# Loading block numbers into registers once per chunk on TensorE and 16 at a time on VectorE in a graph attention kernel

## The edit

TensorE calls `blocks_of` at the first group of a chunk only, for 32 numbers, in place of once in each group for 4. VectorE calls it at every fourth group of sums, for 16 numbers, in place of once in each group; the number of a group's last tile, whose flush comes in the next group, is kept from one group to the next.

```diff
+BG = 8
+DG = 4
...
             def run_chunk(l):
                 def run(c, scores, soft, plan):
+                    blks = ()
                     for g, _, sums, _ in plan:
                         scores_of = (c, g - 1) if g > 0 and scores else (shift(c, -1), NG - 1) if g == 0 and soft else None
-                        if scores:
-                            blks = blocks_of(pe, l, c, g * GT, GT)
+                        if scores and g % BG == 0:
+                            blks = blocks_of(pe, l, c, g * GT, BG * GT)
                         for k in range(GT):
                             if scores:
-                                z_tile(l, c, g, k, blks[k])
+                                z_tile(l, c, g, k, blks[g % BG * GT + k])
...
             def run_chunk(l):
+                held = [(), None]
+
                 def run(c, scores, soft, plan):
                     for g, before, sums, ahead in plan:
-                        if before and sums:
-                            blks = blocks_of(dve, l, sums[0], sums[1] * GT - 1, GT)
-                        elif sums:
-                            blks = (None,) + blocks_of(dve, l, sums[0], sums[1] * GT, GT - 1)
-                        elif before:
-                            blks = blocks_of(dve, l, before[0], before[1] * GT + GT - 1, 1)
+                        if sums and sums[1] % DG == 0:
+                            held[0] = blocks_of(dve, l, sums[0], sums[1] * GT, DG * GT)
+                        blks = (held[1],)
+                        if sums:
+                            blks += held[0][sums[1] % DG * GT:(sums[1] % DG + 1) * GT]
+                            held[1] = blks[GT]
```

## The computation

```python
def _gatv2(x, src, dst, Wl, bl, Wr, br, att, bias):
    h, c = att.shape
    xl = (x @ Wl + bl).reshape(n, h, c)
    xr = (x @ Wr + br).reshape(n, h, c)
    e = leaky_relu(xl[src] + xr[dst], 0.2)
    s = einsum('ehc,hc->eh', e, att)
    m = segment_max(s, dst, num_segments=n)
    a = exp(s - m[dst])
    alpha = a / segment_sum(a, dst, num_segments=n)[dst]
    out = segment_sum(alpha[:, :, None] * xl[src], dst, num_segments=n)
    return out.reshape(n, h * c) + bias
...
h = lrelu(_gatv2(x, ...l0)); h = lrelu(_gatv2(h, ...l1)); h = lrelu(_gatv2(h, ...l2))
h = lrelu(_gatv2(h, ...l3)) + x
...
x = _layernorm(x + normalized(h) * ln_w + ln_b)
```

## The kernel as it stood

| | |
|---|---|
| time, median of 3 runs | 5140.27 us (5139.43 to 5141.7) |
| the profiled execution | 5139.11 us, span 5137.4 us |
| busy: TensorE matmul / weight load | 4561.0 us (89%) / 3517.5 us (68%) |
| busy: VectorE / ScalarE / GpSimd | 3526.3 us (69%) / 1346.5 us (26%) / 3491.6 us (68%) |
| chain that ended last | PE 76%, POOL 7%, DMA 7%, DVE 5%, issue 4% |

### One profiled run, no edit

One profiled execution on the slowest core, in us unless ns is written; L12 is line 12 of the kernel. 1 busy time (PEld: TensorE's weight loads), 2 busy tenths in 40 slices (PEclk: granted clock), 3 DMA queues, 4 the chain that ended last, 5 costly groups with the idle time before them and its releaser, 6 DMA issues.

```text
span 5137.4 us, 134395 instructions
## 1 busy us (share of the span) xinstructions
PE 4561.0 (89%) x43507; PEld 3517.5 (68%) x43507; DVE 3526.3 (69%) x8385; ACT 1346.5 (26%) x4274; POOL 3491.6 (68%) x3708
## 2 busy tenths in 40 slices
PE   0799999999879999999987999999997688888884
PEld 0277777777547777777745777777775566666663
DVE  5357777777766777777775777777777355555556
ACT  0323333333233332333323333333332111112110
POOL 1577777777577777777757777777774777777771
PEclk9999999999989999999998999999997677777775
DMA  2244444444324444444423444444441333333331
GB/s 38 60 130 127 125 126 126 126 126 126 84 80 132 127 126 126 125 126 126 125 63 103 131 126 124 126 126 126 125 126 43 82 82 80 82 82 82 80 81 37
DMA packets 255131, 538.77 MB, mean 105 GB/s; under 512 B 76622, under 2 KB 107556, under 8 KB 254466
## 3 DMA queue, kind: packets, MB, share of 16 engines
q0 software_dynamic: 146880, 389.63, 29.5%
q1 hardware_dynamic: 107618, 140.55, 9.8%
HBM read 516.78 MB, written 13.98 MB: 103 GB/s over the span
## 4 chain that ended last, share of the span: by engine, by line
PE 76%; POOL 7%; DMA 7%; DVE 5%; issue 4%; SPq 0%; DVEq 0%; ACT 0%; POOLq 0%; ACTq 0%
PE ps_o L814 28%; PE ps_z L766 19%; PE ps_z L760 14%; PE ps_s L780 8%; DMA ring<-table,src_e 6%; POOL ring L542 6%; PE ps_o L863 1%; PE ps_m L794 1%; PE ps_s L784 1%; DVE acc L1163 1%; PE ps_s L863 1%; PE ps_m L863 1%; PE ps_z L851 1%; DVE ring L909 0%; PE ps_m L796 0%
## 5 line engine op out<-in xcount | busy, mean ns | idle before, releaser
L542 POOL DMA_INDIRECT ring<-table,src_e x3328 | 3190.3, 959 | 1192.3 <-issue 638.4
L814 PE MATMUL ps_o<-weighted,oh 128*128 128x264 f32 (+1 forms) x6656 | 2113.9, 404 | 39.9 <-DVE acc L1163 35.9
L1163 DVE TENSOR_TENSOR acc<-acc,ps_o 128x264 f32 (+1 forms) x3328 | 1240.5, 373 | 1174.7 <-PE ps_o L814 1120.7
L766 PE MATMUL ps_z<-oht,xr_parts 128*128 128x128 bf16 x17472 | 1725.2, 228 | 1.1
L638 ACT ACTIVATE relu_z<-ps_z 128x512 f32<-128x512 f32 x1456 | 866.6, 595 | 2832.5 <-PE ps_z L766 2817.4
L760 PE MATMUL ps_z<-ident,ring 128*128 128x128 f32 x5824 | 1314.0, 296 | 285.1 <-DMA ring<-table,src_e 276.3
L766 PEld LDWEIGHTS ps_z<-oht,xr_parts 128*128 x17472 | 1412.0, 103 | 124.0 <-issue 5.5
L760 PEld LDWEIGHTS ps_z<-ident,ring 128*128 128x128 f32 x5824 | 811.8, 153 | 673.9 <-DMA ring<-table,src_e 309.1
L814 PEld LDWEIGHTS ps_o<-weighted,oh 128*128 128x128 f32 x6656 | 1113.8, 210 | 116.8 <-DVE acc L1163 91.0
L1146 DVE TENSOR_TENSOR weighted<-ring,ps_p 128x1024 f32<-128x1024 f32 (+1 forms) x784 | 792.4, 1011 | 0.0
L1136 DVE TENSOR_TENSOR oh<-ps_p,loc_e 128x512 f32<-128x512 f32 x832 | 567.0, 681 | 40.4 <-ACT max_e L658 33.8
(11 more groups left out here) (229 smaller groups left out, 2349.8 us busy)
## 6 DMA issues: line engine op xcount, KB each, us to landing
locbc<-loc_rows SPq DMA_DIRECT2D x417, 256.0 KB
ring<-table,src_e POOLq DMA_INDIRECT x3328
ring<-table SPq DMA_DIRECT2D x3, 3250.0 KB, 13.3
table<-ring SPq DMA_DIRECT2D x36, 260.0 KB, 2.3
ring<-table SPq DMA_DIRECT2D x1, 1650.0 KB, 7.7
table<-ring SPq DMA_DIRECT2D x12, 132.0 KB, 2.1
acc<-in_x SPq DMA_DIRECT2D x2, 768.0 KB
ring<-key_rows SPq DMA_DIRECT2D x3, 416.0 KB
```

The lines of the kernel that those rows point to most:

```text
L542: pool.indirect_dma_start(rows(l, x2, t, 1)[:, 0, :], None, table[l][:, :], bass.IndirectOffsetOnAxis(ap=src_e[:, local(l, c, CT, t):local ...
L766: ins = pe.matmul(zk[q], xr_parts[:, r, bass.ds(blk, 1), q * P:(q + 1) * P].rearrange("p b f -> p (b f)"), oht[:, g // 2 % 2, (g % 2 * GT ...
L814: pe.matmul(ps_o[:, k % 2, 0:WS[l]], oh[:, g % 2, k, :], weighted[:, g % 2, k, 0:WS[l]], start=True, stop=True).then_inc(summed, 1)
L1163: dve.tensor_tensor(a, a, ps_o[:, t % 2, 0:WS[l]], ALU.add).then_inc(flushed, 1)
```

## Timing with the edit

The kernel now needs 19.6% more time.

The changed kernel takes 6152.83 us against 5141.73 us: 1,011 us longer, ratio 1.1964 (95% interval 1.1951 to 1.1976). It is slower, where a gain of 2% was forecast.

What follows compares the result with a forecast made beforehand. TensorE was taken to set the pace in the first three layers: 1.7 us saved a chunk, less 0.4 for the remaining load, leaves 1.3, over 3 x 26 chunks 100 us. Forecast 5,040 us, between 4,985 and 5,095.

Steps and rivals of the forecast that it cites:

- the cost of a number: TensorE's remaining load a chunk: 28 more numbers at about 6.5 ns add 0.2 us, 0.5 at triple slope; 0.4 taken.
- The way to the other side: TensorE's load: 0.25 us per number, not fixed; 32 hold it 8 us, kernel near 5,540 us; chance of slower 0.07.
- That VectorE's loads cost nothing: VectorE's loads hide in its waits for sums, 216 of 1,070 us in one layer; sixteen numbers stay under 0.5 us.
- the fourth layer, which waits for gathers, pays nothing: Fourth layer: no change; gathers take 5.0 us a group, groups about 5.3 now, 5.1 after; GpSimd just keeps up.
- a load of four on TensorE shows about 0.24 us a group: TensorE, first three layers: the tile behind a load lasts 1.30 us against 1.06; seven loads removed a chunk save 1.7 us.

## Afterwards

### Why the prediction was wrong

- The main cause of the slowdown is that the merged loads do not start on a multiple of 16 bytes (below: on 16 bytes). A load of block numbers that starts off 16 bytes takes some 0.22 to 0.23 us for each number, and the change makes such loads long: 7.54 us for 32 on TensorE, 3.61 us for 16 on VectorE, whose loads of four had started on 16 bytes and taken 0.34 us. With the numbers moved three words, so that the same loads start on 16 bytes, they took 2.13 and 1.10 us, and the kernel 5118.47 us in place of 6152.83.
- On TensorE the loads together even became a little shorter, from 832 x 1.001 = 833 us to 104 x 7.542 = 784 us. But of a load of 1.00 us only about 0.24 us showed, as TensorE worked off its queue meanwhile; behind a load of 7.54 us it stood still for 6.37 us.
- The step that failed is the cost of a number. The prediction took it from VectorE's loads of one and of four before the change, 324 and 343 ns, so 6.5 ns a number, gave TensorE at most three times that, and put 0.4 us on the 28 more numbers of the remaining load. They cost 6.5 us: from 4 to 32 numbers TensorE pays (7,542 - 1,001) / 28 = 234 ns each. The load of four in that pair started on 16 bytes, where four numbers cost hardly more than one; the loads that the change makes do not.
- The trace before held a point against that slope. VectorE's load of three numbers in layer 1 takes more than twice as long as a load of four, in the source view of the kernel before:

```profile
L361 DVEq TENSOR_LOAD <-block_row x1: 757/757/757, 1560.8 to 1560.8; - x1
```

  One number 324 and three 757 is 216 ns a number; TensorE's four at 1,001 ns lie near the same line (973). Two points from one engine were extrapolated eightfold, past a third point that did not fit, and the threefold difference between the engines was passed over as a property of TensorE. That load says nothing of the start: with the numbers moved three words it started on 16 bytes and took 758 ns all the same.
- The way to the other side had been named nearly rightly: that TensorE's 1.00 us is a cost per number, 0.25 us each, so that a load of 32 holds it for 8 us. That happened (7.54 us), though by the start of the load and on VectorE too; it had been given little weight. Its 5,540 us, 400 us more than before, come close to what merging TensorE's loads alone cost: 5623.78 us, 482 more.
- That VectorE's loads cost nothing was wrong too. They were put under 0.5 us for sixteen and took 3.61, more than its waits could hide: with VectorE's loads alone merged TensorE waited 422.6 us for flushes, and the kernel took 5526.27 us.
- That the fourth layer, which waits for gathers, pays nothing held with either engine's loads merged alone (-1 and +5 us), and not with both (+99 us).
- What held, nearly: that a load of four on TensorE shows about 0.24 us a group in the first three layers. In the kernel before with its numbers moved three words, where the load takes 0.33 us in place of 1.00, they ended 124.6 us sooner, 0.20 us for each of 624 groups; VectorE's loads had become longer there, from 0.34 to 0.96 us.
- But the way to have that gain was to move the row, not to merge the loads: moved alone it took 5019.28 us, and with merged loads as well 5118.47 us. The merged load of 2.13 us outlasts what TensorE has queued: TensorE stood idle behind it 75 times, 68.2 us in all, and behind a load of 0.33 us not at all.

The Trainium skill, "Runtime: NRT & Kernel Launch", section "Instruction fetch mechanics", gives about 200 ns a register for register loads, in bulk too. Its case is a load from HBM; the loads here come from SBUF, and those that do not start on 16 bytes come near it at 220 ns a number on VectorE, (3,606 - 964) / 12, and 234 ns on TensorE. Loads of whole fours that start on 16 bytes do not, with four numbers for 332 to 343 ns; for them the measurement decides.

### What to carry to other kernels

A register load holds up its engine's queue: behind one of 7.54 us TensorE stood still for 6.37 us. So load whole fours of 4-byte numbers, start each load on a multiple of 16 bytes, and keep it short enough to hide behind queued work: here loads of four at 0.33 us beat loads of 32 at 2.13 us. Before merging small operations, take the slope from all sizes and starts that the trace has, and explain a point that does not fit before extrapolating. The queue's own instructions (PEldq, DVEq) are not in the busy times: ask for the source line of the load itself.

### What the runs showed of the hardware

- A register load of four numbers from SBUF that starts on 16 bytes took 332 ns on TensorE and 343 ns on VectorE, hardly more than a load of one number (309 to 324 ns). Loads of 16 and 32 that start there took about 0.25 us more for each further four: (2,132 - 332) / 7 = 257 ns on TensorE, (1,100 - 343) / 3 = 252 ns on VectorE. That a single fetch brings the 16 bytes is a reading that fits these lengths; no run looked inside a load.
- Starts one word and three words past 16 bytes were both slow: 1.00 us and 0.96 us for four. A load of three numbers took 757 ns from one word past 16 bytes and 758 ns from a start on 16 bytes. A start on 8 bytes was not tried.
- Both engines' loads follow nearly the same line, and the threefold difference between them before the change was the start of the load.
- While TensorE stood still for 6.3 us its granted clock averaged 0.69, from 1.00 before. It was 0.50 for the next 2.5 us, and its first multiplications took 0.66 us in place of 0.38.
